# Four-layer graph network: who weighs the last two chunks of a round in the 8-head attention passes

### What does this kernel compute?

```python
for l in range(L):                                  # L = 3, H = 8, HD = 32, D = 256
    xh = x.reshape(N, H, HD)
    Q, K, V = typed_transform(xh, W_Q[l] / W_K[l] / W_V[l], node_type)
    kt = typed_transform(K[src], W_E[l], edge_type)
    scores = sum(Q[dst] * kt, -1) / scale * mu[l].T[edge_type]
    e = exp(scores - segment_max(scores, dst)[dst])
    w = e / (segment_sum(e, dst)[dst] + 1e-10)
    agg = segment_sum(V[src] * w[..., None], dst)
    attn = agg.reshape(N, D) @ Wo[l] + bo[l]
    x = layer_norm(x + attn); x = layer_norm(x + gelu(x @ w1 + b1) @ w2 + b2)
```

### What was edited?

In the 8-head passes ScalarE no longer scales the chunks 14 and 15 of a round, and the semaphore for that is gone. VectorE's last weighing of a round covers four chunks instead of two. TensorE's last group of matmuls of a round waits for nothing of its own any more: the wait at the start of the last quarter covers it.

```diff
@@ tensor, agg
-                        if dots and n == NU - 1:
-                            e.wait_ge(s_mp, w + 1)
-                        elif n % QU == 0:
+                        if n % QU == 0:
                             e.wait_ge(s_m, w * NQ + n // QU + 1)
@@ scalar
                         nc.scalar.copy(ring[:, w % RW, :, D:W8], ex_t.rearrange("p (h c) -> p c h", h=HD)).then_inc(s_ex, 1)
-                        if dots:
-                            e.wait_ge(s_ex, w + 1)
-                            for c in (WC - 2, WC - 1):
-                                for h in range(HD):
-                                    v = ring[:, w % RW, c, h * HW:(h + 1) * HW]
-                                    last = nc.scalar.activation(v, v, ACT.Copy, scale=ring[:, w % RW, c, D + h:D + h + 1])
-                            last.then_inc(s_mp, 1)
@@ vector, weigh
-                        c1 = 4 * q + (2 if dots and q == NQ - 1 else 4)
+                        c1 = 4 * q + 4
```

More of the change, by code:

```diff
@@ L676, in attend @@
                  "acc", "d", "ma", "ab", "ac", "max"))
-            s_mp = s.sem("mp")
             s_g = [[s.sem(f"g{b}{q}") for q in range(NQ)] for b in range(RW)]
```

### Where does the old version spend its time?

The page is one execution under the profiler, slowest core; times in us unless marked ns, Lnnn a source line. Parts: engine busy times, 40 slices in busy tenths (PEclk is TensorE's granted clock), DMA queues, the critical chain, the costliest instruction groups (busy, mean ns, idle before and its releaser), DMA issues. The chain is left out here.

```text
span 6258.4 us, 90240 instructions
## 1 busy us (share of the span) xinstructions
PE 4725.9 (76%) x24003; PEld 3604.8 (58%) x24003; DVE 3873.1 (62%) x9169; ACT 3549.2 (57%) x8843; POOL 3728.4 (60%) x3964
## 2 busy tenths in 40 slices
PE   4656577767776777667887997888997888897775
PEld 3555444445554555456665885666885666774443
DVE  7322333347776677769997438998447998663333
ACT  2444343335554555367775767776676776556554
POOL 0777677747772777337775327775226776116775
PEclk9655566667777777689988998988998898996666
DMA  1111233345543555347776127776227777224334
GB/s 56 63 57 56 88 105 105 105 105 134 134 133 70 133 134 134 74 162 237 236 235 170 53 82 235 236 232 175 65 70 226 233 235 201 83 88 128 104 104 101
DMA packets 392038, 841.12 MB, mean 134 GB/s; under 512 B 92953, under 2 KB 203451, under 8 KB 388163
## 3 DMA queue, kind: packets, MB, share of 16 engines
q0 software_dynamic: 209680, 603.03, 34.9%
q1 hardware_dynamic: 173696, 228.71, 11.4%
q10 hardware_dynamic: 8243, 4.30, 0.2%
HBM read 727.80 MB, written 107.96 MB: 134 GB/s over the span
## 5 line engine op out<-in xcount | busy, mean ns | idle before, releaser
L700 POOL DMA_INDIRECT ring<-tab_kv,idx_i x1392 | 1321.3, 949 | 474.7 <-issue 399.7
L1122 PE MATMUL pp<-ring,oh 128*128 128x256 f32 x1760 | 794.4, 602 | 305.4 <-DMA ring<-tab_h,idx_i 115.9
L700 POOL DMA_INDIRECT ring<-tab_z,src_i x880 | 836.5, 951 | 285.2 <-issue 250.4
L769 PE MATMUL pp<-ring,X 128*128 128x264 f32 x2784 | 828.7, 443 | 102.0 <-DVE ring L930 82.0
L1122 PEld LDWEIGHTS pp<-ring,oh 128*128 128x128 f32 x1760 | 466.2, 291 | 633.4 <-issue 300.2
L1256 DVE TENSOR_TENSOR acc<-acc,pp 128x256 f32 x880 | 370.3, 421 | 730.6 <-PE pp L1122 660.2
L938 DVE TENSOR_TENSOR acc<-acc,pp 128x264 f32 x1576 | 669.3, 425 | 233.6 <-PE pp L769 139.6
L726 PE MATMUL pq<-Qs,oht 128*128 x6816 | 703.7, 244 | 77.6 <-ACT oht L800 54.8
L726 PEld LDWEIGHTS pq<-Qs,oht 128*128 128x128 bf16 x6816 | 571.2, 104 | 268.4 <-issue 117.1
L930 DVE TENSOR_TENSOR ring<-ring,pc 128x1024 f32<-128x1024 f32 (+1 forms) x568 | 643.0, 1133 | 128.0 <-PE pc L746 128.0
L769 PEld LDWEIGHTS pp<-ring,X 128*128 128x128 f32 x2784 | 561.4, 215 | 243.5 <-DVE ring L930 89.4
(11 more groups left out here) (357 smaller groups left out, 8525.2 us busy)
## 6 DMA issues: line engine op xcount, KB each, us to landing
oht<-lo_row_p SPq DMA_DIRECT2D x174, 256.0 KB
tab_kv<-X SPq DMA_DIRECT2D x100, 384.0 KB, 3.3
oht<-lo_row_s SPq DMA_DIRECT2D x110, 256.0 KB, 3.6
drow<-in_dst SPq DMA_DIRECT2D x25, 1024.0 KB
tab_h<-hs SPq DMA_DIRECT2D x25, 1024.0 KB, 4.4
ring<-tab_kv,idx_i POOLq DMA_INDIRECT x1392, 4.0
tab_kv<-room SPq DMA_DIRECT2D x50, 384.0 KB, 3.0
ring<-tab_z,src_i POOLq DMA_INDIRECT x880, 2.9
```

Of the source, the lines that this page charges most:

```text
L700: nc.gpsimd.indirect_dma_start(out=ring[:, w % RW, c, :], out_offset=None, in_=table, in_offset=bass.IndirectOffsetOnAxis(ap=idx[:, w * WC ...
L769: last = nc.tensor.matmul(pp[n % NB][:, 0:W8], oh[:, w % 2, UC * n + c, :], ring[:, w % RW, UC * n + c, 0:W8], start=(c == 0), stop=(c == ...
L1122: last = nc.tensor.matmul(bank[:, c * D:(c + 1) * D], oh[:, b, 2 * k + c, :], ring[:, b, k, c, :], start=True, stop=True)
```

### How fast was the old version?

| | before |
|---|---|
| median of 3 runs (lowest to highest) | 6271.98 us (6269.17 to 6276.76) |
| profiled execution, its span | 6260.1 us, 6258.4 us |
| busy over the span: TensorE / VectorE / ScalarE / GpSimd | 76% / 62% / 57% / 60% |
| weighing by VectorE, all passes (L930) | 568 instructions, 643.0 us |
| scaling by ScalarE (L834) | 1392 instructions, 304.5 us |
| gathers of the 8-head passes (L700, `tab_kv`) | 1392 instructions, 1321.3 us |
| first to last gather of the first 8-head pass | 2804.4 to 3386.3 us |

### What did the forecast say?

It took GpSimd (20.05 us a round) and VectorE (19.62, then 20.16) as almost equally full: 0.54 less 0.30 of room left 0.24 us, 21 us over 87 rounds, less some 3 at pass ends, +18: 6290 us, between 6276 and 6310.

### Did it help?

Change in run time: +0.15%.

| | before | after |
|---|---|---|
| median of 40 runs (lowest to highest) | 6275.45 us (6259.48 to 6286.43) | 6284.0 us (6275.65 to 6292.29) |
| ratio, 95% interval | | 1.0015 (1.001 to 1.002) |
| profiled execution, span | 6260.1 us, 6258.4 us | 6284.26 us, 6282.4 us |
| busy: TensorE / VectorE / ScalarE / GpSimd | 76 / 62 / 57 / 60% | 74 / 62 / 52 / 59% |

The ratio is worth 9.4 us (6.3 to 12.6). The medians lie 8.6 us apart. The two profiled executions lie 24 us apart, since that of before is one of its fastest: 8.5 of the 24 us lie ahead of the first instruction that the change touches (the first gather of the first 8-head pass starts at 2804.4 us before and at 2812.9 us after). So single executions give mechanisms here, and the timed runs give the price.

A forecast was written before the change was run, and what follows sets the result against it.

The forecast's parts named there:

- the last weighing costs 0.54 us more a round: VectorE's last weighing in 8-head rounds: 1.22 us in place of 0.68, in an engine that works in order.
- ScalarE's 3.50 us a round of small scalings set nothing: ScalarE in 8-head rounds: its scalings end after 3.50 us, long before VectorE's own weighing, so off the path.
- the way the forecast gave for the other side: ScalarE done sooner, TensorE stops delaying VectorE's additions, 32 us come back, kernel near 6261 us; chance of faster 0.04.
- GpSimd would come to wait for ring space: Gathers in 8-head passes: with VectorE's round 0.11 us above GpSimd's pace, GpSimd waits for ring space instead of leading.
- the room: VectorE's idle on gathers, 4.2 + 3.3 = 7.5 us in some 25 rounds, absorbs 0.30 of 0.54 us a round.
- the ends of the passes: First and last rounds of each 8-head pass absorb part of their added work, some 3 us, leaving +18 us.
- the term for TensorE: VectorE's 9.3 us of waits on TensorE in some 25 rounds stay, since those matmuls follow the same weighing.
- the pace that held the rounds: GpSimd's gathers in mid-pass, one every 1.253 us, make 20.05 us a round, beside VectorE's undisturbed 19.62 us.
- the stated range: Whole kernel after the change: 6290 us predicted, between 6276 and 6310 us.
- its lower bound: All 87 rounds: VectorE's 20.16 us exceeds GpSimd's pace by 0.11 us a round, 10 us in all.
- its base, 6272 us: Time of the kernel before on which the forecast's +18 us to 6290 us was put.

### Why the direction was right and the size too large

The main cause of the measured outcome: VectorE sets the length of a round in the 8-head passes, and weighing two more chunks makes its undisturbed round 0.53 us longer (19.62 to 20.15 us; 87 rounds, 46 us). Of that only 9.4 us (6.3 to 12.6) reach the end, above all because TensorE's clock is then cut in fewer rounds, and a cut round (a mean granted clock of 0.84 or less) takes about 1 us more: of 75 middle rounds (25 in each of the three passes) 35 were cut before and 17 after. In these two traces the account is: 0.53 us more of VectorE work, less 0.17 us that its uncut rounds had spent waiting for data (they grow by 0.36, from 19.82 to 20.18), less 0.20 us for the smaller part of cut rounds (0.467 x 0.94 - 0.227 x 1.06). That leaves 0.16 us a round, or 14 us in 87 rounds. Single executions scatter: the kernel in which ScalarE's scalings were only dropped (two of 16 chunks then go unweighed, and VectorE's weighing stays short) had 51 of 75 rounds cut and a mean of 20.45 us, which makes the clock's part 0.44 us and leaves nothing of the price. So the timed 9.4 us stand for the price, and the traces for its parts. With a quarter of the gathers gone, so that no wait for data was left to absorb anything, the price was no higher, 7.0 us (five and six executions): 45 of 75 rounds were cut without the change and 21 with it.

The rounds show how the clock can give back so much. In long stretches of a pass cut and uncut rounds follow each other in a regular order, and its mean length is the same before and after. Here are 12 rounds of the kernel before and 10 of the kernel after, 20.48 us a round in both (stretch, length, busy us of TensorE, weight loads, VectorE, ScalarE, GpSimd, the clock granted to TensorE, DMA share, GB/s):

```profile
4048.36:4294.17 245.81, 214.23 (x1140) 163.03 (x1140) 229.75 (x421) 180.88 (x492) 183.65 (x195) 0.88 0.77 233
```
```profile
3107.94:3312.73 204.79, 166.04 (x950) 126.20 (x950) 195.73 (x351) 115.80 (x250) 151.64 (x160) 0.95 0.77 232
```

With a quarter of the gathers gone, 20 rounds took 409.63 us without the change and 409.61 us with it. So in this order VectorE's added work costs nothing, and the middle rounds differ (20.26 and 20.42 us) by the stretches without it, as from 2915.24 to 3054.84 us in the kernel before: seven uncut rounds in a row, 19.94 us each in the mean.

Point by point:

- That the last weighing costs 0.54 us more a round, in an engine that works in order, was right: 0.53 us.
- That ScalarE's 3.50 us a round of small scalings set nothing was right. With the scalings dropped alone the kernel took 6275.73 us beside 6274.12 us, a ratio of 1.0001 (0.9991 to 1.0011). With ScalarE kept busy and VectorE taking everything it took 6281.24 us, the same as the full change within the interval. This also settles the way the forecast gave for the other side, that an idle ScalarE lets TensorE's matmuls come sooner and VectorE's waits of 9.3 us in 25 rounds come back: they went from 9.3 to 8.2 us, and no time was won.
- That GpSimd would come to wait for ring space was right too. Its waits for TensorE, before from 2860 to 3370 us and after from 2870 to 3380 us:

```profile
POOL ring L700 <- PE pp L769: 7.9, 26, 0.3
```
```profile
POOL ring L699 <- PE pp L766: 18.5, 44, 1.9
```

- The step that failed is the room: VectorE was said to idle 0.30 us a round on the gathers, so that 0.54 - 0.30 = 0.24 us would stay, 21 us in all, 18 after the ends of the passes. The sum was twice the measured price. Of the 7.5 us of idle time counted as room, 4.2 were labelled "issue" and put down to gathers by assumption. They weren't: these eight waits lie one each in eight of the cut rounds, all in front of the third product, and none lies in an uncut round. After the change there are six of them, one in each of the six cut rounds, and with a quarter of the gathers gone, when no wait for a gather was left, there were 17, one in each of 17 cut rounds, 9.3 us in all. Such a wait ends just when TensorE's query rows become ready, here at 3082.69 + 2.17 = 3084.86 us (start, duration; timeline of the kernel before):

```profile
3082.69 2.17 PE L726 MATMUL pq<-Qs,oht 128*128 x12
...
3084.95 1.22 DVE L855 TENSOR_TENSOR X<-ring,pq 128x1024 f32<-128x1024 f32 x1 [0.35 <-issue]
```

  A cut round laid beside an uncut one, instruction by instruction, has the whole difference there. VectorE's first two additions of TensorE's sums and its third product, first in the cut round that begins at 3157.54 us, then in the uncut one that begins at 3178.18 us:

```profile
3163.15 0.43 DVE L938 TENSOR_TENSOR acc<-acc,pp 128x264 f32 x1
...
3164.96 0.43 DVE L938 TENSOR_TENSOR acc<-acc,pp 128x264 f32 x1 [0.25 <-PE pp L769]
...
3166.87 1.22 DVE L855 TENSOR_TENSOR X<-ring,pq 128x1024 f32<-128x1024 f32 x1 [0.35 <-issue]
```
```profile
3183.56 0.42 DVE L938 TENSOR_TENSOR acc<-acc,pp 128x264 f32 x1
...
3185.03 0.42 DVE L938 TENSOR_TENSOR acc<-acc,pp 128x264 f32 x1
...
3186.50 1.21 DVE L855 TENSOR_TENSOR X<-ring,pq 128x1024 f32<-128x1024 f32 x1
```

  Counted from the start of its round the first is 0.23 us late, the second 0.57, the third 1.01, and nothing ahead of them or behind them adds to it; the round is 1.02 us longer. All three take what TensorE makes. So the room on the gathers was 3.3 us in some 25 rounds, 0.13 us a round, and 0.17 us over the three passes. With that alone the forecast would have come out higher, 0.54 - 0.17 = 0.37 us a round or 32 us, and further off.
- The other half of the failed step is the term for TensorE. The forecast left VectorE's waits for it as they were and put the clock at nothing; the account above gives it 0.20 to 0.44 us a round. It took 19.62 us for every round of VectorE, and 20.05 us, from the gathers, for the pace that held the rounds. VectorE's own mean was a mixture of 19.62 and 20.76 us that happened to lie near it: with a quarter of the gathers gone, and GpSimd waiting for ring space for 140 of 510 us, the middle rounds still averaged 20.32 us.
- That the time lies in the stated range, 6276 to 6310 us, is partly luck: room that isn't there stood in for a clock that wasn't in the sum. That the measured 9.4 us are nearly the 10 us of its lower bound (20.16 us for VectorE's round less 20.05 for GpSimd's pace, 87 times) is chance too, since that pace didn't hold the rounds. And its base, 6272 us, was 3.5 us below the later median of the kernel before, which brought the measured time nearer to the 6290 us.
- What took the rest, then, was not the room of one engine beside another but the clock. A fall of it in the kernel before, in stretches ahead of it, in it and behind it:

```profile
3052.00:3057.00 5.00, 3.23 (x24) 2.21 (x22) 4.41 (x16) 0.76 (x4) 3.78 (x5) 0.98 0.76 215
3057.00:3063.00 6.00, 6.00 (x20) 4.65 (x21) 5.61 (x9) 5.97 (x21) 4.48 (x6) 0.50 0.80 249
3063.00:3073.00 10.00, 9.53 (x57) 7.47 (x56) 9.42 (x14) 8.35 (x19) 7.56 (x9) 0.97 0.79 234
```

  The columns are as in the tables of rounds: length, busy TensorE, weight loads, VectorE, ScalarE, GpSimd, clock. The clock falls to 1.2 GHz just behind the part of a round in which VectorE computes the maxima, and TensorE is busy 3.23 of the 5.00 us ahead of it. It stays there while the first eight matmuls on the weighed values run. In the cut round that begins at 3157.54 us and in the uncut one behind it, those are:

```profile
3160.93 3.89 PE L769 MATMUL pp<-ring,X 128*128 128x264 f32 x8
...
3181.24 2.02 PE L769 MATMUL pp<-ring,X 128*128 128x264 f32 x8 [0.21 <-DVE ring L930]
```

  3.89 us against 2.02: for that stretch VectorE, which adds their sums and needs the next query rows, follows TensorE. What TensorE did just ahead of the fall doesn't tell a cut round from an uncut one. It waited for the last of VectorE's maxima in both, first ahead of the fall shown, then in the uncut round that begins at 3096.27 us:

```profile
3054.97 0.49 PE L736 MATMUL pc<-ident,scw 128*128 128x128 f32 x2 [1.17 <-DVE X L907]
...
3096.41 0.49 PE L736 MATMUL pc<-ident,scw 128*128 128x128 f32 x2 [1.17 <-DVE X L907]
```

  The Trainium skill ("TensorE: Matmul & The Clock Gate", "HAM oscillation — how this bites in real kernels") describes a wait for data that throttles TensorE, so that the next group of matmuls starts at the low clock. The trace agrees on the two levels, and a wait does stand ahead of the fall, 1.17 us long; but the uncut round has the same wait and no fall, and TensorE was busy for 65% of the 5 us ahead of the fall. So that description alone doesn't account for the falls here.

Shown is that a longer VectorE round goes with fewer cut rounds, in four pairs of kernels: with all gathers and ScalarE without its scalings (51 to 17 of 75), with all gathers and ScalarE busy (35 to 17), with a quarter of the gathers gone (45 to 21), and with a third of the query-row matmuls gone too (56 to 26). The clock averaged over whole executions says the same: 0.779 before (22 executions), 0.794 after (40). How it does so stays open, and so does why the regular order has a mean of 20.48 us. It isn't a fixed number: with a quarter of the gathers and a third of the query-row matmuls gone and the short weighing, ten rounds in one pass averaged 20.45 us and eight in another 20.05, and with the long weighing 21 rounds averaged 20.48. In no other pair do these means differ, and no other pair has so high a price. That TensorE's share of busy time falls is no sufficient account: with a third of the query-row matmuls left out, TensorE was busy for 244 of 300 us instead of 261, and 56 of 75 rounds were cut instead of 45. Nor was a kernel run in which the clock isn't cut at all, so the full 46 us were never seen at the end; the nearest is the pair with a quarter of the gathers and a third of the query-row matmuls gone, 25.6 us apart (four and eight executions).

### What carries over to other kernels?

Divide a steady loop into its rounds and list their lengths with the granted clock before two engines are compared by their paces: a mean of two kinds of rounds can lie near another engine's pace by chance, and then the room read off it isn't there. Where TensorE's clock is cut in part of the rounds, work added to the engine that sets the round may be given back in part; here a fifth of 46 us reached the end. The same pairs read backwards warn that work taken away may bring less than its duration. Before room is taken from waits, ask of each label which engine it names; "issue" names none. Then look at which rounds the waits stand in, and lay a long round beside a short one instruction by instruction: where the distance grows is where the time goes.

### What did the runs show of the hardware?

- On one core, with TensorE busy 81% of an uncut round (15.81 of 19.62 us), the granted clock still falls to 0.50 again and again: of 75 middle rounds of the kernel before 35 had a mean clock of 0.83 or 0.84 and 17 more 0.91 or 0.92. In the seven looked at closely the fall covers at least a part of the first eight matmuls on the weighed values.
- A short fall costs nothing here, a long one does: rounds with a mean clock of 0.91 took 19.62 us as those with 1.00 did although TensorE was busy 17.17 us in place of 15.81; rounds with 0.84 took 20.6 to 20.9. The two differ in the length of the fall, about 3.5 and 6.9 us, and in these two rounds also in its place, 3.8 and 1.9 us behind the start of the round; no run tells which of the two counts. A round with a short fall, the fall itself, and the long one in the round that begins at 3054.84 us, all of the kernel before:

```profile
3015.43:3035.06 19.63, 17.17 (x95) 12.87 (x95) 18.96 (x36) 15.07 (x41) 14.75 (x17) 0.91 0.80 239
...
3019.25:3022.75 3.50, 3.50 (x13) 2.39 (x12) 3.50 (x8) 3.47 (x10) 2.59 (x4) 0.51 0.77 231
...
3056.75:3063.65 6.90, 6.80 (x23) 5.27 (x24) 6.50 (x9) 6.84 (x24) 5.25 (x6) 0.51 0.81 245
```

- Less work on TensorE didn't keep the clock up: without a third of the query-row matmuls its mean clock from 3000 to 3300 us was 0.87, as with them.
- Rounds with and without such falls can keep one mean length although the work of the engine that sets them changes: 20.48 us a round with a VectorE round of 19.62 us and with one of 20.15 (12 and 10 rounds in the two kernels; 20 and 20 with a quarter of the gathers gone).
- Sixteen small scalings a round on ScalarE, 3.50 us long, cost neither time nor clock beside the other engines: without them the ratio was 1.0001 (0.9991 to 1.0011) and the clock over whole executions 0.781 beside 0.779.
